# Attention with relative positions: near units of four query tiles, position terms and maximum in one VectorE instruction per tile

### What is the reference?

```python
rel = jnp.arange(t)[None, :] - jnp.arange(t)[:, None]
rel_pos = jnp.clip(rel + ATT_SPAN, 0, 2 * ATT_SPAN - 1)
p2c_pos = jnp.clip(-rel + ATT_SPAN, 0, 2 * ATT_SPAN - 1)
scores = jnp.einsum('bhqd,bhkd->bhqk', Q, K) * scale
c2p = jnp.take_along_axis(c2p, rel_pos[None, None, :, :], axis=-1)
p2c = jnp.take_along_axis(p2c, p2c_pos[None, None, :, :], axis=-1)
p2c = jnp.swapaxes(p2c, -1, -2)
scores = scores + c2p + p2c
probs = jax.nn.softmax(scores, axis=-1)
ctx = jnp.einsum('bhqk,bhkd->bhqd', probs, V)
```

### Which lines change?

A near unit now holds four query tiles and, for each of them, two quarters of one parity (quarters 0 and 2, or 1 and 3), so a head still has 8 near units, and the same blocks in all. VectorE handles each tile of a unit with one `tensor_tensor_reduce` over 2 x 64 keys, which adds the position term, stores the sum and accumulates the maximum: four such instructions for a unit where there were an addition and a reduction. A bank is free for TensorE when the fourth has ended. The maximum goes to one column of `mx` for a tile and parity, in place of two. The strips keep their form.

```diff
@@ -72,6 +72,7 @@
 N_TAB = 2 * NT // TG
 N_WIN = 8
 N_STRIP = 4
+N_KEPT = 2 * NT
 N_NEAR = N_TAB + N_WIN + N_STRIP
 N_FAR = NT * FU
 N_UNITS = N_NEAR + N_FAR
@@ -529,13 +530,19 @@
 
             return h - p + 2
 
+        def near_unit(w):
+
+            g, side = divmod(w, 2)
+            return g, side, [(i, c, 2 * c + side) for i in range(g * TG, (g + 1) * TG) for c in range(2)
+                             if not (i == 0 and 2 * c + side == 0) and not (i == NT - 1 and 2 * c + side == 3)]
+
         def window_tiles(n):
 
-            q, g = (n % 4, n // 4) if n < N_WIN else (-1 if n < N_WIN + 2 else 4, n % 2)
+            q, g = -1 if n < N_WIN + 2 else 4, n % 2
             first, end = g * GI, (g + 1) * GI
-            if q <= 0 and g == 0:
+            if q < 0 and g == 0:
                 first += 1
-            if q >= 3 and g == 1:
+            if q > 3 and g == 1:
                 end -= 1
             return q, first, end
 
@@ -561,7 +568,7 @@
                 tiles = slice(group * TG, (group + 1) * TG)
                 if group == 0 and not is_first(ha):
 
-                    sp.wait_ge(near_kept, ha * N_WIN)
+                    sp.wait_ge(near_kept, ha * N_KEPT)
                 for u in (2 * group, 2 * group + 1):
                     sp.wait_ge(ext_out[u % SLOTS_T], (ha * N_TAB // SLOTS_T + u // SLOTS_T + 1) * 16)
                 sp.dma_start(c_win[:, tiles, :], skewed(0, group, (0, P), P - 1)).then_inc(c_in[group], 16)
@@ -696,7 +703,7 @@
                 if n < N_TAB:
                     pe.wait_ge(ext_kept, (ha + 1) * N_TAB + n + 1)
                 elif n < N_TAB + N_WIN:
-                    pe.wait_ge(near_kept, ha * N_WIN + n - N_TAB + 1)
+                    pe.wait_ge(near_kept, ha * N_KEPT + (n - N_TAB + 1) * TG)
                 elif n < N_NEAR:
                     pe.wait_ge(strip_kept, ha * N_STRIP + n - N_TAB - N_WIN + 1)
                 elif n < N_UNITS:
@@ -725,20 +732,20 @@
                 if pos == 0:
                     pe.wait_ge(stack_a[pa], loads_of(ha, pa) * 80)
                 if n < N_TAB + N_WIN:
-                    q, first, end = window_tiles(n - N_TAB)
-                    for group in range(max(first * 4 // NT - (q == 0), 0), min((end + (q == 3) + TG - 1) // TG, NT // TG)):
+                    g, side, blocks = near_unit(n - N_TAB)
+                    for group in range(max(g + side - 1, 0), min(g + side + 1, NT // TG)):
                         pe.wait_ge(p_in[group], (ha + 1) * 32)
-                    v = out.rearrange("p (i k) -> p i k", k=SPAN)[:, 0:end - first, :]
-
-                    keys = slice(SPAN * (1 - q % 2), SPAN * (2 - q % 2))
+                    v = out.rearrange("p (i c k) -> p i c k", c=2, k=SPAN)
+
+                    keys = slice(SPAN * (1 - side), SPAN * (2 - side))
                     rows = slice(keys.start, keys.start + ROW_M)
-                    for i in range(first, end):
-                        nc.tensor.matmul(v[:, i - first, :], qa[rows, pa, P * i:P * (i + 1)],
+                    for i, c, q in blocks:
+                        nc.tensor.matmul(v[:, i % TG, c, :], qa[rows, pa, P * i:P * (i + 1)],
                                          la[rows, pa, P * i - SPAN + SPAN * q:P * i + SPAN * q],
-                                         start=(i == first), stop=False, skip_group_check=True)
-                    for i in range(first, end):
-                        j, c = i + (-1, 0, 0, 1)[q], P if q < 2 else 0
-                        last = nc.tensor.matmul(v[:, i - first, :], p_win[keys, j, c:c + P], ident[keys, keys],
+                                         start=((i, c, q) == blocks[0]), stop=False, skip_group_check=True)
+                    for i, c, q in blocks:
+                        j, at = i + (-1, 0, 0, 1)[q], P if q < 2 else 0
+                        last = nc.tensor.matmul(v[:, i % TG, c, :], p_win[keys, j, at:at + P], ident[keys, keys],
                                                 is_transpose=True, start=False, stop=True, skip_group_check=True)
                 elif n < N_NEAR:
 
@@ -896,23 +903,26 @@
                             continue
                         if n >= N_NEAR or n < N_TAB + N_WIN:
                             dve.wait_ge(unit, ha * N_COUNTED + counted_to(ha, pos))
-                        if n < N_NEAR:
+                        if n < N_TAB + N_WIN:
+                            g, side, _ = near_unit(n - N_TAB)
+                            dve.wait_ge(c_in[g], (ha + 1) * 16)
+                            if n == N_TAB and isinstance(ha, int) and ha == 0:
+                                dve.wait_ge(made, 1)
+                            if n == N_TAB and not (isinstance(ha, int) and ha < 2):
+
+                                dve.wait_ge(pv, (ha - 1) * NT)
+                            banked = bank(ha, pos).rearrange("p (i c k) -> p i c k", c=2, k=SPAN)
+                            for i in range(g * TG, (g + 1) * TG):
+                                c = slice(int(i == 0 and side == 0), 2 - int(i == NT - 1 and side == 1))
+                                kept = win[:, pa, i, SPAN:SPAN + WIN].rearrange("p (c b k) -> p c b k", b=2, k=SPAN)
+                                added = c_win[:, i, :].rearrange("p (c b k) -> p c b k", b=2, k=SPAN)
+                                nc.vector.tensor_tensor_reduce(
+                                    kept[:, c, side, :], banked[:, i % TG, c, :], added[:, c, side, :], 1.0, -3.0e38,
+                                    ALU.add, ALU.max, mx[:, i, 1 + side:2 + side]).then_inc(near_kept, 1)
+                        elif n < N_NEAR:
                             q, first, end = window_tiles(n - N_TAB)
                             kept = win[:, pa, first:end, SPAN * (q + 1):SPAN * (q + 2)]
-                            if n < N_TAB + N_WIN:
-                                for group in range(first // TG, (end + TG - 1) // TG):
-                                    dve.wait_ge(c_in[group], (ha + 1) * 16)
-                                if n == N_TAB and isinstance(ha, int) and ha == 0:
-                                    dve.wait_ge(made, 1)
-                                if n == N_TAB and not (isinstance(ha, int) and ha < 2):
-
-                                    dve.wait_ge(pv, (ha - 1) * NT)
-                                banked = bank(ha, pos)[:, 0:SPAN * (end - first)].rearrange("p (i k) -> p i k", k=SPAN)
-                                nc.vector.tensor_tensor(kept, banked, c_win[:, first:end, SPAN * q:SPAN * (q + 1)], ALU.add
-                                                        ).then_inc(near_kept, 1)
-                                dve.wait_ge(near_kept, ha * N_WIN + n - N_TAB + 1)
-                            else:
-                                dve.wait_ge(strip_kept, ha * N_STRIP + n - N_TAB - N_WIN + 1)
+                            dve.wait_ge(strip_kept, ha * N_STRIP + n - N_TAB - N_WIN + 1)
                             nc.vector.reduce_max(mx[:, first:end, q + 1], kept, AX.X).then_inc(win_max, 1)
                         else:
                             i, u = divmod(n - N_NEAR, FU)
```

### Where does the old version spend its time?

How to read it: one execution, slowest core, us unless ns; L and a number is a source line. 1 busy time by engine, 2 the same in 40 slices (tenths; PEclk the granted TensorE clock), 3 DMA queues, 4 the chain that set the end, 5 groups by cost and what they waited for, 6 DMA issues and landing times. The chain is left out here.

```text
span 1820.8 us, 31236 instructions
## 1 busy us (share of the span) xinstructions
PE 1441.0 (79%) x10665; PEld 757.8 (42%) x10665; DVE 1293.9 (71%) x3592; ACT 1029.0 (57%) x1940; POOL 535.8 (29%) x625
## 2 busy tenths in 40 slices
PE   5465898998998998898898898873566665589996
PEld 3232343343343343343343343222345454467885
DVE  6475777777777777777777777606788998558784
ACT  1111654654654654654654654560487887639996
POOL 2405144244244244244244244132222222101111
PEclk9555988988988988988988988986677877899998
DMA  7798857757758757757757756000789999425443
GB/s 140 219 213 217 214 136 180 192 132 180 194 132 180 194 134 178 194 132 180 193 133 179 194 133 155 3 23 21 319 342 357 367 370 354 185 96 195 180 171 147
DMA packets 182662, 339.48 MB, mean 186 GB/s; under 512 B 20594, under 2 KB 159218, under 8 KB 174338
## 3 DMA queue, kind: packets, MB, share of 16 engines
q1 hardware_dynamic: 171778, 198.62, 43.8%
q0 software_dynamic: 9216, 138.94, 19.6%
q10 hardware_dynamic: 1536, 0.20, 0.1%
HBM read 257.04 MB, written 80.27 MB: 185 GB/s over the span
## 5 line engine op out<-in xcount | busy, mean ns | idle before, releaser
L861 ACT ACTIVATE at_prob<-at_scores 128x1024 f32<-128x1024 f32 x512 | 517.8, 1025 | 450.7 <-PE at_scores L787 449.4
L919 DVE TENSOR_REDUCE at_mx<-at_ring 128x1 f32<-128x416 f32 (+1 forms) x989 | 524.3, 586 | 209.5 <-PE at_ring L757 207.7
L646 POOL TENSOR_SCALAR at_win<-at_win,at_mrow 128x384 f32<-128x384 f32 x256 | 312.8, 1250 | 230.2 <-DVE at_mrow L923 230.2
L816 PE MATMUL at_ctx<-at_prob,at_vh 128*32 128x512 f32 x2048 | 292.9, 647 | 2.2 <-ACT at_prob L861 0.3
L1305 ACT ACTIVATE le_q_prod<-le_q_rows,le_q_hid 128x128 f32<-128x128 f32 x768 | 228.4, 387 | 90.4 <-DVE le_q_hid L1278 89.2
L1274 DVE CUSTOM_DVE_ANT_0 le_q_prod<-le_q_rows,le_q_token 128x128 f32<-128x128 f32 x768 | 214.4, 346 | 17.6 <-DMA le_q_rows<-in_v_leaves,le_q_index 7.3
L1369 PE MATMUL le_q_ps<-ident,le_q_prod 128*128 128x128 f32 x768 | 132.9, 346 | 115.5 <-ACT le_q_prod L1305 115.1
L653 POOL COPY at_ext<-at_ext 128x512 f32<-128x512 f32 x128 | 76.9, 616 | 492.6 <-ACT at_ext L847 492.6
L757 PE MATMUL at_ring<-at_ra,at_qa 57*128 57x416 bf16 (+7 forms) x586 | 178.3, 364 | 40.9 <-DVE at_mx L919 23.8
L757 PE MATMUL at_ring<-at_la,at_qa 57*128 57x416 bf16 (+9 forms) x587 | 153.9, 325 | 34.5 <-DVE at_mx L919 22.6
L1369 PEld LDWEIGHTS le_q_ps<-ident,le_q_prod 128*128 128x128 f32 x768 | 117.9, 181 | 132.9 <-ACT le_q_prod L1305 132.9
(11 more groups left out here) (234 smaller groups left out, 1837.6 us busy)
## 6 DMA issues: line engine op xcount, KB each, us to landing
skew_scratch<-at_ext SPq DMA_DIRECT2D x128, 512.0 KB, 7.2
at_c_win<-skew_scratch SPq DMA_DIRECT2D x64, 512.0 KB, 8.8
at_p_win<-skew_scratch SPq DMA_DIRECT2D x128, 256.0 KB, 8.7
at_la<-k_left_stack SPq DMA_DIRECT2D x32, 240.0 KB
at_lb<-k_left_stack SPq DMA_DIRECT2D x32, 240.0 KB
at_qa<-q_stack SPq DMA_DIRECT2D x32, 228.0 KB
at_qb<-q_stack SPq DMA_DIRECT2D x32, 228.0 KB
at_ra<-k_left_stack SPq DMA_DIRECT2D x32, 192.0 KB
```

The costliest lines, as they stand in the source:

```text
L646: nc.gpsimd.tensor_scalar(near, near, mrow[:, pb, i:i + 1], None, ALU.subtract).then_inc(win_less, 1)
L816: last = nc.tensor.matmul(ctx_ps[32 * g:32 * (g + 1), :], vh[:, pb, j, :], prob[:, (2 * j + half) % 4, b * BANK:(b + 1) * BANK], start=(j ...
L861: nc.scalar.activation(prob[:, n % 4, :], scores[:, n % 2, :, :].rearrange("p b q -> p (b q)"), ACT.Exp, scale=SCALE).then_inc(exped, 1)
L919: nc.vector.reduce_max(mx[:, i, 6 + u:7 + u], bank(ha, pos)[:, 0:far_units(i)[u][0]], AX.X).then_inc(far_max, 1)
```

### How long did it take before?

| | |
|---|---|
| time, median of 3 runs | 1823.97 us (1823.64 to 1825.15) |
| profiled execution, its own time | 1822.57 us |
| its span in the profile | 1820.8 us |
| TensorE matmul busy | 1441.0 us, 79% |
| VectorE busy | 1293.9 us, 71% |
| ScalarE busy | 1029.0 us, 57% |
| GpSimd busy | 535.8 us, 29% |
| mean granted TensorE clock | 0.839 |

### Faster or slower?

Faster: a run takes 2.4% less time than it did.

The changed kernel takes 1780.35 us (median of 4 runs, 1777.69 to 1785.70) against 1824.56 us for the kernel before. The ratio is 0.9761, with a 95% interval of 0.9734 to 0.9789: 44 us less. The forecast was 1816 us with a range that ended at 1802 us.

What follows compares the result with a forecast made beforehand. VectorE was taken to set the pace for about half the near units, TensorE for the rest. Of 19 us saved on VectorE some 10 us count, less 2 us for late banks: 1816 us, 8 in 10 between 1802 and 1833.

Steps and rivals of the forecast that it cites:

- The cost of the new instruction: VectorE's near units: four instructions at 0.28 us take near 1.2 us, not 1.32, saving about 0.15 us a unit.
- The share that reaches the end: Of 19 us of VectorE's time saved over 128 near units, about half counts, some 10 us.
- the first stretch: Start of a head: VectorE 11.68 us and TensorE 11.42 us busy of 14; VectorE sets the pace.
- the second stretch with near units: Later in a head: TensorE busy 11.86 us of 12, VectorE with 3 us of slack.
- The late release of a bank: Near units: banks come free after about 1.2 us, not 0.68 us; up to 0.4 us more wait, 2 us off.
- The rival: Near units: PSUM reads without overlap take 1.72 us a unit, about 1850 us, half that 1832; slower had chance 0.25.

### Why was the prediction wrong: the direction held, one term was too small and one was left out?

**What the time went to.** The change cut VectorE's time in a near unit from 1.32 to 0.85 us, 3.8 us in a head. With a reduction of 0.45 us put behind each near unit, all else as changed, the kernel took 1822.64 us against 1824.20 us before (ratio 0.9993, 0.9983 to 1.0003): that time is the main cause of the 44 us. The new layout with the old addition and reduction, at nearly the same VectorE time, took 1812.61 us, so measured from there it is 32 us and not 42; the other 10 us went with the clock for a reason that stays open. VectorE's time acts in two ways. TensorE runs at half clock (1.2 GHz) in one stretch of every head, whose length differs from head to head. At an equal time at half clock a head is 1.26 to 1.29 us shorter (65.67 to 64.41 us, and 68.27 to 66.98 us). And heads spend 11.29 us at half clock in the mean, not 16.54, which goes with the other 1.90 us of 3.17 us a head: heads of the kernel before with 10.24 and with 17.07 us at half clock differ by 0.38 us for each us. Between the first and the last write of the row maxima lie 15 heads; they took 1028.7 us before and 982.8 us after, and that is all of the gain.

**The cost of the new instruction: wrong, the first failed step.** The prediction took 1.2 us for a unit: four times the 0.28 us at which the same operation starts in the routed leaves of the feed-forward part, and some more for the change of instruction kind. It called the saving 0.15 us; 1.32 less 1.2 is 0.12. In the near units it starts every 0.211 us, with nothing lost at the change, and a unit saves 0.47 us. The leaves start their accumulator from an SBUF operand, the near units from an immediate. With an SBUF operand in the near units the instruction lasted 0.35 us and started every 0.27 us, and the kernel took 1794.49 us. The size was read off a row with a different operand.

**The share that reaches the end: right in place, too large in size.** The prediction said that of a head's eight near units only the four of the first stretch, where TensorE waits for VectorE, would pay. At equal clock the gain does arise there. From the one head of before with 10.24 us at half clock to the mean of the eight of after, the part of the head with near units 1 and 2 went from 8.43 to 7.59 us and the part with 3 and 4 from 5.18 to 4.23 us, 1.8 us together. But the parts with strips and near units behind them gave 0.6 us back (5.49 to 5.83, 4.99 to 5.14, 5.29 to 5.40 us). So 1.27 us of the 3.8 us saved in a head reached the end at equal clock, a third and not half. With 0.47 us a unit the prediction's own sum would have come to 128 x 0.47 / 2 = 30 us, less 2: 1796 us. That is still 16 us above the measured time, although its 28 us are more than the direct gain of 15 x 1.27 = 19 us.

**TensorE's clock: left out, the second failed step.** The prediction read TensorE as 11.86 us busy of 12 in the second stretch with near units and took it for a stage that TensorE bounds whatever VectorE does; no term of its sum stands for the clock. But 5 of these 12 us ran at half clock, and the mean granted clock there was 0.79: the part of a head with near units 5 and 6 took 7.08 us with 17.07 us at half clock and 4.99 us with 10.24 us. In the 7.3 us before its clock falls TensorE is only 70% busy (5.08 us of 7.29), and 1.8 us of the 2.2 us without work are waits for VectorE, 0.9 us for the row maxima and 0.9 us for a near unit's addition. With a dozen matmuls that compute nothing put among the first units of a head it was 6.70 us busy there, the clock stayed full, and the kernel before took 1787.08 us in place of 1823.25 us. In the changed kernel it is 5.54 us of 7.30, and the clock comes back earlier in most heads:

```profile
482.38:489.68 7.30, 5.54 (x58) 2.32 (x59) 6.09 (x26) 1.61 (x2) 6.78 (x6) 1.00 0.34 66
```

The Trainium skill, in "TensorE: Matmul & The Clock Gate", "A second HAM failure mode: psum-queue depth-cycling", describes another kernel of this kind: TensorE idles briefly between groups of matmuls as it cycles through PSUM banks, and its clock swings between half and full. This case's trace agrees, with three banks, waits of 0.9 us and a half-clock stretch in every head.

**The late release of a bank: small.** The prediction took 2 us off because a bank would come free 1.2 us after VectorE starts on it, not 0.68 us; it was 0.85 us. These are the waits of TensorE's weight loads and matmuls for near units from 200 to 1000 us (us in total, times, longest), before:

```profile
PEld at_ring L757 <- DVE at_win L911: 20.4, 35, 1.2
PE at_ring L757 <- DVE at_win L911: 10.7, 12, 0.9
```

And after:

```profile
PEld at_ring L764 <- DVE at_mx L919: 26.3, 48, 0.8
PE at_ring L764 <- DVE at_mx L919: 10.2, 25, 0.5
```

That is 6 us more for the weight loads and nothing more for the matmuls, in more but shorter waits. What the release costs by itself no run shows; the parts of a head with near units 1 to 4 became shorter in spite of it.

**The rival: did not come.** The prediction's way to a slower kernel was that PSUM as a source, in two runs of 64, would make the instruction run without overlap, 1.72 us a unit. It overlaps as in the leaves. Neither PSUM nor the two runs cost anything that shows: with the leaves' kind of start value the near units keep the leaves' pace, 0.27 us, and with an immediate they are faster, 0.211 us.

**What stays open.** The new layout with the old two instructions took 1812.61 us against 1823.25 us, though VectorE's time rose. At equal time at half clock its heads are not shorter (65.86 to 66.08 us against 65.67), so it gained by the clock, 14.44 us a head at half clock in place of 16.54. Why it did is not shown. So the time at half clock does not follow from VectorE's time alone: with the time given back it was 16.28 us, with the layout alone, at nearly the same VectorE time, 14.44 us. Nor does it follow from how busy TensorE is before its clock falls: that is 5.08 us of 7.3 in the kernel before, in the layout alone and with the time given back, and 5.54 us in every head of the changed kernel, whether it then has 6.83 or 17.07 us at half clock. How much of the 1.90 us would be there with another small shift of the heads was not settled.

### What carries over to other kernels?

Before a stage is called bound by TensorE, look at the granted clock in that stage and multiply the busy time by it: 11.86 us at a clock of 0.79 is, as an estimate, work for 9.4 us at full clock. At half clock a busy engine may be a symptom, and what makes it idle before its clock falls the cause. Take the cost of an instruction from a row with the same operands, a start value in SBUF or an immediate included. Where heads or iterations with the same instructions differ in length in one trace, compare those with an equal time at half clock first; that splits a gain into its direct part and what goes with the clock. A price per us at half clock holds only for the range in which it was read, here 0.38 us above 10.24 us and about 0.12 us below.

### What did the runs show of the hardware?

- Heads with the same instructions had half-clock stretches of 6.83 to 17.07 us in one execution of the changed kernel, and took 63.45 to 66.98 us. In the kernel before the price was 0.38 us for each us between 10.24 and 17.07 us (65.67 and 68.27 us). Below that it was an estimate of 0.12 us, from the 5.49 us that strips and the far units behind them took in the head with 10.24 us and the 4.25 us in filled heads at full clock. In the part with near units 3 and 4 half clock cost nothing (5.30 us, and 5.34 us at full clock with filler). The Trainium skill, in "TensorE: Matmul & The Clock Gate", "Terms", puts the penalty at the throttled time times one minus the clock ratio, an estimate of 0.5 us here for each us; the traces show less, 0.38 and 0.12 us.
- Ten spots of filler, 12 matmuls of 128 x 128 float32 a head, held the clock at full in 12 of 13 heads of the kernel before (0.26 us a head at half clock in place of 16.54), and this outweighed their cost: 36 us faster.
- A fused addition and maximum over 128 float32 elements from PSUM and SBUF started every 0.211 us with an immediate start value and every 0.27 us with one from SBUF, 0.287 and 0.346 us long, and the accumulator read of 0.08 us behind it cost no time of its own.
